# Four buffers for the split query and key tiles, and a reordered channel attention, in a two-layer hybrid transformer kernel

**Profiler page.** One profiled execution on the slowest core, in us unless ns is written; L12 is line 12 of the kernel. 1 busy time (PEld: TensorE's weight loads), 2 busy tenths in 40 slices (PEclk: granted clock), 3 DMA queues, 4 the chain that ended last, 5 costly groups with the idle time before them and its releaser, 6 DMA issues. The chain is left out here.

```text
span 979.9 us, 16314 instructions
## 1 busy us (share of the span) xinstructions
PE 697.7 (71%) x5714; PEld 384.7 (39%) x5714; DVE 676.9 (69%) x1937; ACT 430.5 (44%) x656; POOL 359.4 (37%) x536
## 2 busy tenths in 40 slices
PE   5878999988999799988976335887337570268860
PEld 3534443443443443434315223554126560146540
DVE  6797999989999799979905776552037568855420
ACT  3624777766777477766772210323124420012220
POOL 6743222232222222222221005587633120066875
PEclk9957999989999799989988556999769795579996
DMA  4631011120112201120006541243330060013432
GB/s 124 205 102 34 32 42 43 60 71 29 46 45 73 66 29 42 58 75 28 13 12 188 179 153 33 63 74 69 30 89 1 0 204 1 0 44 64 88 53 23
DMA packets 64721, 63.29 MB, mean 65 GB/s; under 512 B 7290, under 2 KB 53380, under 8 KB 64644
## 3 DMA queue, kind: packets, MB, share of 16 engines
q1 hardware_dynamic: 53380, 53.89, 17.5%
q0 software_dynamic: 11264, 8.40, 6.5%
HBM read 35.40 MB, written 26.48 MB: 63 GB/s over the span
## 5 line engine op out<-in xcount | busy, mean ns | idle before, releaser
L877 DVE TENSOR_REDUCE blockmax<-ps 128x4 f32<-128x512 f32 x576 | 359.4, 683 | 45.9 <-PE ps L1438 25.8
L1251 ACT ACTIVATE probs<-ps 128x1024 f32<-128x1024 f32 (+3 forms) x384 | 292.0, 809 | 146.2 <-PE ps L1468 139.7
L1432 PE MATMUL ps<-ka,qa 48*128 48x256 bf16 (+3 forms) x960 | 202.9, 307 | 19.3 <-DVE blockmax L877 10.6
L569 POOL TENSOR_SCALAR_AFFINE_SELECT probs<-probs 128x512 f32<-128x512 f32 x128 | 81.0, 634 | 278.5 <-ACT probs L1251 277.6
L1484 PE MATMUL ps<-probs,vaug 128*32 128x512 f32 (+3 forms) x1536 | 169.4, 513 | 13.4 <-issue 7.5
L1468 PE MATMUL ps<-qa,ka 51*128 51x512 bf16 (+3 forms) x768 | 151.5, 337 | 2.2 <-ACT probs L1251 1.5
L740 POOL DMA_INDIRECT probs<-xn_dram,idx x64 | 62.0, 968 | 152.8 <-issue 84.5
L1468 PEld LDWEIGHTS ps<-qa,ka 51*128 51x128 bf16 x768 | 47.1, 94 | 136.7 <-ACT probs L1251 108.0
L1436 PE MATMUL ps<-halves_cut,halves_id 64*128 64x128 bf16 x512 | 99.6, 228 | 0.0
L1432 PEld LDWEIGHTS ps<-ka,qa 48*128 48x128 bf16 x960 | 82.4, 97 | 40.4 <-DVE blockmax L877 31.9
L1438 PE MATMUL ps<-halves_cut,halves_id 64*128 64x64 bf16 x512 | 88.3, 196 | 0.0
(11 more groups left out here) (252 smaller groups left out, 1036.2 us busy)
## 6 DMA issues: line engine op xcount, KB each, us to landing
o_dram<-osum SPq DMA_DIRECT2D x16, 256.0 KB, 2.0
xn_dram<-probs SPq DMA_DIRECT2D x16, 256.0 KB, 2.6
q_dram<-split SPq DMA_DIRECT2D x8, 384.0 KB, 2.7
k_dram<-split SPq DMA_DIRECT2D x8, 384.0 KB, 3.2
qa<-q_dram SPq DMA_DIRECT2D x32, 96.0 KB
ka<-k_dram SPq DMA_DIRECT2D x32, 96.0 KB
V<-wp_dram SPq DMA_DIRECT2D x8, 384.0 KB, 3.2
AO<-wp_dram SPq DMA_DIRECT2D x8, 384.0 KB, 3.3
```

The lines of the kernel that those rows point to most:

```text
L569: return gp.affine_select(out=out, in_=out, pattern=pattern, base=base, channel_multiplier=mult, compare_op=op, fill=fill)
L877: dve.tensor_reduce(blockmax[c][:, maxima_at(c, n):maxima_at(c, n) + 4], bank.rearrange("p (k c) -> p k c", k=4), AX.X, ALU.max).then_inc( ...
L1251: act.activation(probs[t % NP][:, 2 * pr:2 * pr + 2, off:512], ps[:, 2 * pr:2 * pr + 2, off:512], ACT.Exp, scale=SCALE).then_inc(exp_ok, 1)
L1432: ins = pe.matmul(bank[:, at * P:(at + k) * P], qa[par][mine, jp, qb * P:(qb + 1) * P], ka[par][mine, jp, kb * P:(kb + k) * P], start=True ...
```

**Timings so far.**

| what | value |
|---|---|
| time, median of 3 runs | 985.16 us (980.73 to 988.68) |
| time of the profiled execution | 981.92 us |
| its span | 979.9 us |
| VectorE busy | 676.9 us (69%) |
| TensorE matmul busy | 697.7 us (71%) |
| ScalarE busy | 430.5 us (44%) |
| GpSimd busy | 359.4 us (37%) |
| mean granted TensorE clock | 0.862 |

**Reference program.**

```python
# B, S, D = 4, 1024, 128; all float32
x = x + causal_attention(layernorm(x))     # 16 heads of 8, weights and biases
x = x + ffn(layernorm(x))                  # 8 experts, each takes its best 512 tokens
x = x + channel_attention(layernorm(x))    # below
x = x + ffn(layernorm(x))                  # the same weights again

def channel_attention(query):              # balance t = 0.5, 16 heads of 8
    q, k, v = (mp_linear(query, w, gain) for w in (w_q, w_k, w_v))
    q, k = mp_normalize(q, axis=head_dim), mp_normalize(k, axis=head_dim)
    scores = einsum('bnsh,bnsk->bnhk', q, k / sqrt(S))   # 8x8 per head
    attn = softmax(scores, axis=3)
    out = mp_linear(einsum('bnhk,bnsk->bnsh', attn, v), w_o, gain)
    return (query * (1 - t) + out * t) / sqrt((1 - t)**2 + t**2)
```

**Change tried.** The split tiles become four for queries and four for keys. The two new pairs lie over the memory of `probs2` and `probs3`, which the causal attention writes later; unit u uses tile u mod 4, each with a semaphore of its own. In the channel attention the first two variance calculations cover two units each (before: one unit, then three), the statistics of units 4 to 7 are taken before the loop over units, and the third variance calculation comes after unit 0 of the loop (before: after unit 1). The small products of the first two batches (`through_output(0)`, `from_values(0)`, `mixer(0)`) move from within the loop to its end. The mixed units get a fourth bank (6), so that `mixed(3)` is ahead of `through_output(1)`; `shares(1)`, and ScalarE's part of `through_output(1)`, move ahead of the first new variances. GpSimd normalises six units for the next layer (before: four), and VectorE the last two after all variances (before: two after each of the last two batches).

```diff
-    split = [[sb(f"split{s}{h}", [P, 3, 512], BF16) for h in range(2)] for s in range(2)]
     rest = [[sb(f"rest{s}{h}", [P, 512]) for h in range(2)] for s in range(2)]
...
         return part.rearrange(f"p ({' '.join(names)}) -> p {' '.join(names)}", **dict(zip(names, shape)))
+
+
+    NSP = 4
+    split = [[sb(f"split{s}{i}", [P, 3, 512], BF16) if i < 2 else over_a(("p2", "p3")[s], [3, 512], BF16)
+              for i in range(NSP)] for s in range(2)]
+    taken["p2"] = taken["p3"] = 0
...
         "qk_ps", "v_ps", "hi_ok", "rest_ok", "mid_ok", "lo_ok", "v_sb"))
-    stored = [sem("stored0"), sem("stored1")]
+    stored = [sem(f"stored{i}") for i in range(NSP)]
     pads_ok = sem("pads_ok")
...
-    B_LN, LATE = 4, 4
-    CSB, MIXB, T2B = (6, 1), (2, 3, 4), (0, 5)
+    B_LN, LATE = 4, 6
+    CSB, MIXB, T2B = (6, 1), (2, 3, 4, 6), (0, 5)
...
                     sp.dma_start(qk_dram[s][b, :, :, 512 * h:512 * h + 512].rearrange("t p n -> p t n"),
-                                 split[s][h][:]).then_inc(stored[h], 16)
+                                 split[s][u % NSP][:]).then_inc(stored[u % NSP], 16)
...
                 if u == 2:
-                    for h in range(2):
-                        sp.wait_ge(stored[h], 32)
+                    for i in range(2):
+                        sp.wait_ge(stored[i], 32)
                     sp.wait_ge(pads_ok, 1)
...
                     load_qk(0, (u - 2,))
-            for h in range(2):
-                sp.wait_ge(stored[h], 32 * B)
+            for i in range(NSP):
+                sp.wait_ge(stored[i], 32 * (2 * B // NSP))
             sp.wait_ge(pads_ok, NQ)
...
             for u in range(2 * B):
-                gp.wait_ge(ln_ok, B_LN + (1 if u == 0 else 2 if u < 4 else 3))
+                gp.wait_ge(ln_ok, B_LN + (1 if u < 2 else 2 if u < 4 else 3))
                 reached(gp, bt_ps, u - 1)
...
                     dve.scalar_tensor_tensor(rest[s][h][:], ps[:, 2 + 2 * s + h, :], bias[:, s:s + 1],
-                                             split[s][h][:, 0, :], ALU.add, ALU.subtract).then_inc(rest_ok, 1)
+                                             split[s][u % NSP][:, 0, :], ALU.add, ALU.subtract).then_inc(rest_ok, 1)
                 for s in range(2):
                     dve.wait_ge(mid_ok, 2 * u + s + 1)
-                    dve.tensor_tensor(split[s][h][:, 2, :], rest[s][h][:], split[s][h][:, 1, :],
+                    dve.tensor_tensor(split[s][u % NSP][:, 2, :], rest[s][h][:], split[s][u % NSP][:, 1, :],
                                       ALU.subtract).then_inc(lo_ok, 1)
...
             stats_of_unit(0)
-            variances(B_LN, STATS + 1, 0, 4)
-            for u in range(1, 4):
+            stats_of_unit(1)
+            variances(B_LN, STATS + 2, 0, 8)
+            stats_of_unit(2)
+            stats_of_unit(3)
+            variances(B_LN + 1, STATS + 4, 8, 16)
+            for u in range(4, 2 * B):
                 stats_of_unit(u)
-            variances(B_LN + 1, STATS + 4, 4, 16)
             for s in range(2 * B):
                 sums(s)
-                if s < 2:
-                    stats_of_unit(4 + 2 * s)
-                    stats_of_unit(5 + 2 * s)
                 if s == 5:
...
                     shares(0)
-                if s == 7:
-                    mixer(0)
                 scaled_keys(s)
-                if s == 1:
+                if s == 0:
                     variances(B_LN + 2, STATS + 8, 16, NB)
+            mixer(0)
             row_maximum(1)
...
             add_mixed(1)
+            shares(1)
             new_variances(0)
-            shares(1)
             add_mixed(2)
...
                 new_variances(b)
-                dve.wait_ge(ln_ok, B_LN + 4 + b)
-                if b == 2:
-                    dve.wait_ge(fs[1].x_ok, fs[1].x_ok_0 + LATE)
-                normalize(1, (2 * b, 2 * b + 1))
+            dve.wait_ge(ln_ok, B_LN + 7)
+            dve.wait_ge(fs[1].x_ok, fs[1].x_ok_0 + LATE)
+            normalize(1, range(LATE, 2 * B))
...
-                reached(act, stored[h], b * 32)
                 u = 2 * b + h
+                reached(act, stored[u % NSP], 32 * (u // NSP))
                 for s in range(2):
                     act.wait_ge(qk_ps, 2 * u + s + 1)
-                    act.activation(split[s][h][:, 0, :], ps[:, 2 + 2 * s + h, :], ACT.Identity,
+                    act.activation(split[s][u % NSP][:, 0, :], ps[:, 2 + 2 * s + h, :], ACT.Identity,
                                    bias=bias[:, s:s + 1]).then_inc(hi_ok, 1)
...
                     act.wait_ge(rest_ok, 2 * u + s + 1)
-                    act.activation(split[s][h][:, 1, :], rest[s][h][:], ACT.Copy).then_inc(mid_ok, 1)
+                    act.activation(split[s][u % NSP][:, 1, :], rest[s][h][:], ACT.Copy).then_inc(mid_ok, 1)
...
-            deviations(B_LN, 0, 4)
+            deviations(B_LN, 0, 8)
             keep_turned(0)
-            deviations(B_LN + 1, 4, 16)
+            deviations(B_LN + 1, 8, 16)
             for s in range(2 * B):
...
                 norms(s)
-                if s == 1:
+                if s == 0:
                     deviations(B_LN + 2, 16, NB)
...
                     exponentials(0)
-                if s == 6:
-                    through_output(0)
+            through_output(0)
...
             exponentials(1)
+            through_output(1)
             new_deviations(0)
-            through_output(1)
             turned(1, (0,))
...
                     channel_scores(s - 1)
-                if s == 6:
-                    through_output(0)
-                if s == 7:
-                    from_values(0)
+            through_output(0)
             channel_scores(2 * B - 1)
+            from_values(0)
...
             pe.wait_ge(qkn_ok, 2 * B)
-            for u in range(3):
+            for u in range(4):
                 mixed(u)
             through_output(1)
-            mixed(3)
             from_values(1)
```

**Estimate beforehand.** Waits in the split stage and channel attention were taken to lie on the path that sets the end, with VectorE bounding the causal attention. 5 + 2 + 2.9 + 1.7 = 11.6 us, so 985.2 falls to 973.5 us, between 968 and 980.

**Effect.** The edit saved 1.2% of the run time.

The kernel with the change takes 972.28 us (median of 4 runs, 970.53 to 975.79) against 982.94 us before in the same comparison: a ratio of 0.9875, 95% interval 0.9834 to 0.9916 (the ratio is estimated from all runs; the two medians alone give 0.989). Timed once more in more rounds it gave 0.9879, 0.9853 to 0.9906. So it is faster; that it is faster by over 1% is likely, but both intervals reach a little above 0.99.

What follows compares the result with a forecast made beforehand.

Steps and rivals of the forecast that it cites:

- The split tiles: Split stage: ScalarE's two long waits for stores go; VectorE's 4.4 us plus a little comes back, 5 us.
- The first units: Channel attention: second unit's normalisation starts about 1 us earlier, third variance blocks ScalarE less (1.63 us); 2 us together.
- The products moved out of the loop: Channel attention: first two batches' products no longer hold ScalarE ahead of unit 7, whose sums waited 3.94 us; 2.9 us go.
- The end of the stage: Channel attention behind the loop: waits of 1.52 and 2.15 us go, against about 2 us for moved products; net 1.7 us.
- The price of the moved products: Behind the channel attention's loop: mixer(0) and its products now follow the last keys, costing about 2 us.
- the two removed waits: Behind the loop: mixed(3) no longer waits 1.52 us, and VectorE loses one block of normalisation of 2.15 us.
- The loop's own pace: Steps of units 3 to 5 in the channel attention's loop: the forecast left them as they were, with no term.
- way to a slower end: First loads bound the first scores; products and GpSimd's six units become a long chain: about 988 us, 0.04 for slower.

**Why the prediction was right in its sum, and where steps of it failed.**

The forecast was 973.5 us, 11.6 us less than 985.2 us, and the time measured is 972.3 us, a ratio of 0.988 in two comparisons. The main cause of the gain is the one named, waits taken out of two stretches on the path. VectorE's first long wait for scores in the causal attention ends 5.0 us earlier (82.89 us after, 87.86 us before). The channel stage, from its first statistics to the copy of the router's scores, takes 88.4 to 88.7 us where the kernel before takes 91.4 to 94.4 us. With only the split tiles changed the ratio was 0.9936 (0.9902 to 0.9969), with only the channel attention changed 0.9922 (0.9891 to 0.9953). The terms of the sum fared unequally:

- **The split tiles, forecast 5 us: right.** ScalarE's two waits for stores, 3.34 and 4.04 us, were not to come back whole. VectorE was still busy with other work during the first of them and waited 0.66 us at that point; at the second it waited 4.45 us, and 0.30 us after the change. With the tiles alone the causal attention's first long wait ends at 82.58 us, and from there to the first router's copy it takes 452.52 us against 452.51 us, so the shift passes through. The reason given for that, that VectorE bounds the attention throughout, is not shown: VectorE is not the busiest engine there, as from 88 to 530 us of the kernel before TensorE is busy for 391.9 us and VectorE for 366.3 us.
- **The first units, forecast 2 us: more came, and half the reason failed.** From the first statistics to the sums of unit 2 it takes 24.0 to 24.7 us in place of 27.2 us. The second unit's normalisation does start 1.2 us earlier, counted from the first statistics (5.72 us for 6.89 us). The other half was to be the wait of 1.63 us ahead of unit 2's sums, through the new place of the third variance calculation. That wait only moved, to unit 1's sums, and with the calculation put back after unit 1 the stretch took 24.0 us all the same. What came in its place is the statistics of units 4 to 7, twice 1.64 us in the loop before, which now fall into VectorE's wait for the first sums.
- **The products moved out of the loop, forecast 2.9 us: right.** The step from unit 6 to unit 7 falls from 7.37 to 4.40 us.
- **The end of the stage, forecast 1.7 us net: not as reasoned.** The price of the moved products, from the last sums to the first mixed unit, was forecast as 2 us; it was 1.9 us in the first trace of the change (8.22 us in place of 6.33 us) and 0.5 us in the second (6.78 us, at the full clock). From the first mixed unit to the router's scores the two removed waits were to give 1.52 + 2.15 = 3.67 us; in the first trace it gave 31.44 - 29.11 = 2.33 us, in the second 2.76 us. The forecast passed over the line that puts ScalarE's product copy ahead of its square root. ScalarE then waits for TensorE first and loads the table for the square root, 1.28 us, only afterwards, and VectorE waits 1.81 us. With that line put back this stretch took 27.91 us, 3.53 us less than before. The Trainium skill, page "ScalarE: Activation LUTs", section "What ACT_TABLE_LOAD costs", gives 1283 ns for such a load, and the trace agrees with 1.28 us.
- **The loop's own pace, left out of the sum as unchanged: wrong for the trace that was read.** There the steps of units 3 to 5 took 4.4 to 4.7 us. With the change they take 6.71, 3.59 and 6.71 us, 3.5 us more in all, at a clock of 0.75 in the long ones. The kernel before can do the same: two more traces of it show 94.4 us for the stage, and in one of them these steps take 6.27, 3.59 and 6.72 us. So the same order of steps goes at either pace. With 30 needless transposes added to keep TensorE at work, the stage fell from 88.40 to 84.89 us, and the ratio to 0.9805 (0.9764 to 0.9845).

That the sum came out so near is in part luck. Against the one trace read beforehand the two stretches give 5.0 + 3.15 = 8.1 us, less than forecast. Against the kernel before in its slower pace, where both kernels have the long steps, they give 5.0 + 94.4 - 88.5 = 10.9 us. The measured 0.9879 is 11.9 us of 985.9, with an interval of 9.3 to 14.5 us. What is left between is 1 to 4 us, by the pace at which the timed executions went, which only a trace shows. No trace places it: the stretch from the end of VectorE's first long wait to the first router's copy alone varies from 449.9 to 452.7 us over all traces, with and without the change.

The forecast's way to a slower end was that the first loads become the bound of the first scores and GpSimd's six units a chain longer than the gain. It did not come about. TensorE waits 0.8 us, and still for VectorE's remainder. The last mixed units follow without a wait for GpSimd; behind them TensorE waits 1.16 and 0.62 us for GpSimd's last two units, but these are done at 791.04 us, before VectorE starts the last normalisation at 792.05 us.

**What to carry to other kernels.**

A second trace of the same kernel is worth taking before a short stage is costed from one: here a stage of 91.5 us was 94.4 us in two of three traces of the same program. When a small step moves ahead of another on ScalarE, look for the table load that the second one needs: here it was hidden ahead of the wait, and cost 1.3 us behind it. And when a double buffer is widened, ask what the engine behind the waiting one still had to do: here waits of 3.34 and 4.04 us vanished, and 5.0 us came back, not far above the next engine's longest single wait of 4.4 us.

**What the runs showed of the hardware.**

In the kernel before, TensorE comes to the transposes of unit 4 after the same idle time in two executions and works at different clocks: the granted clock is 1.00 in the one (743.68 to 747.10 us) and 0.57 in the other (743.90 to 747.68 us). In both it had worked for 5.9 us without a gap before the idle time. Timelines of TensorE, first the trace read beforehand, where the transposes and the queries of unit 3 take 0.63 and 1.89 us:

```profile
743.68 0.63 PE L1667 MATMUL ps<-ident,xn 128*128 128x128 f32 x4 [2.31 <-POOL xn L604]
744.15 1.89 PE L1675 MATMUL ps<-wbT,AO 128*128 128x256 f32 x8
...
747.10 1.16 PE L1683 MATMUL ps<-probs 128*128 128x128 f32 x8 [1.06 <-DVE probs L1122]
```

Then the later trace of the same program, where they take 1.08 and 3.06 us, and the next wait is longer in its turn:

```profile
743.90 1.08 PE L1667 MATMUL ps<-ident,xn 128*128 128x128 f32 x4 [2.30 <-POOL xn L604]
744.79 3.06 PE L1675 MATMUL ps<-wbT,AO 128*128 128x256 f32 x8
...
753.16 1.36 PE L1683 MATMUL ps<-probs 128*128 128x128 f32 x8 [2.25 <-DVE probs L1122]
```

The idle time, 2.31 and 2.30 us, does not tell which of the two levels (1.2 and 2.4 GHz) follows; the same program goes either way. In the later trace the loop then goes in pairs: TensorE works two units' parts in one stretch, idles 2.25 us, and works most of the next pair's first half at the lower level again (3.00 us for the queries of unit 5). The two paces of the stage differ by 2.85 us, 0.3% of the span, which is a quarter of the gain that was to be measured.

The Trainium skill, page "TensorE: Matmul & The Clock Gate", section "What's actually happening", says that the moment at which the clock rises differs from run to run of one kernel. The traces of the whole change agree: in both TensorE does the transposes of unit 4 at the lower level (1.06 us) and those of unit 5 at the higher one (0.60 us), but the queries of unit 3 between them take 2.73 us in the first trace and 3.58 us in the second, and the step takes 6.71 and 8.02 us.
